# Gathered graph kernel: more columns picked on TensorE in five banks of 20 rows, scan masks and factors in PSUM

## The chip, the cores and the metric

One Trainium2 chip, one of its cores. The metric is the device time of one execution in microseconds (us); the kernel before takes 16053.67 us, the median of 3 runs (16048.67 to 16054.34). TensorE is called PE in the profile, its weight loads PEld, VectorE DVE, ScalarE ACT, GpSimd POOL and SyncE SP.

## The reference, cut to what matters

Four graph layers run one after the other on the same graph of 12500 nodes (16 numbers each) and 400000 edges, sorted by their end node. Each layer takes for every edge the row of its start node, makes a message of it, and sums the messages by end node. After each layer stands a residual and a layer norm.

```python
# layer 0: the edge's own 16x16 matrix from a small MLP over edge_attr
messages = einsum('ei,eio->eo', node_attr[src], (relu(edge_attr @ W1 + b1) @ W2 + b2).reshape(-1, 16, 16))
# layer 1: two graph convolutions
norm = dis[r] * ew * dis[c];  out = segment_sum(xw[r] * norm[:, None], c)
# layer 2: hyperbolic, the matrix by edge type (230 types)
msg_tan = einsum('ei,eio->eo', h_tan[src], rel_weight[etype]) + rel_emb[etype]
# layer 3: the matrix by edge type (90 types), times an attention term of start, edge and end
msg = einsum('ei,eio->eo', h[src], W_rel[rel_type]) * e;  h_out = segment_sum(msg, dst)
```

## The kernel before, in words

The edges lie as 128 partitions x 3125 columns. The kernel makes five **passes** over them (pass 0 for layer 0, passes 1 and 2 for the two convolutions of layer 1, pass 3 for layer 2, pass 4 for layer 3), each of 125 **chunks** of 25 columns: a loop of 25 iterations with 5 chunks each (`s` = 0 to 4). Every chunk goes through all engines, and buffers of 3 to 5 chunks let the engines run apart.

A chunk needs the table row of the start node of each of its 128 x 25 edges. Two ways lead there:

- **Gather.** POOL issues one indirect DMA per column (L637), 128 rows each, from the node table in DRAM into the tile `deep`. It waits only until the chunk's indices are loaded (L634).
- **Pick.** The last `PK[l]` columns of a chunk (11, 11, 4, 5 in passes 1 to 4) are picked out of the table on PE. The table (12500 rows = 125 groups of 100) lies in SBUF as 125 partitions x 100 rows, cut into `BK` = 4 banks of `JR` = 25 rows (`tparts`, two fp32r parts whose sum is the fp32 value). ACT makes a one-hot for each column and bank: the distance |code - partition| (L938 in passes 1 and 2, L988 in passes 3 and 4), then relu(1 - distance) into fp32r (L944, L994). PE multiplies one-hot by table, BK x 2 matmuls per column into one PSUM bank (L797, L855). DVE makes the selector of the row inside the bank (`sel`, L1254), multiplies PSUM by it (L1451; L1292 in passes 3 and 4) and reduces over the JR rows (L1442; L1275). So a group of columns costs DVE one product and one reduction over (columns x 16 x JR) elements, 17 instead of 16 in pass 4.

What follows in a chunk, by pass:

- Passes 1 and 2: DVE multiplies the rows by the edge weights (L1460), runs the segmented sum as one scan along the columns (L1229: `mask` x running + new, `mask` is 1 where an edge has the same end node as the one before), and copies the sums out to `msg` (L1237), which counts `chunks_done`. PE writes the picks of a chunk in four groups (3, 3, 3, 2 columns), by turns into PSUM banks 0 to 2 and 4 to 6. A group waits until DVE has multiplied the group before the last (`picks_free`). ACT writes a group's one-hots into `hot` as soon as PE has done that group of the chunk before (`picks`).
- Passes 3 and 4: after the picks, PE multiplies type one-hots by the table of matrices, 4 columns at a time (`QUADS`, seven per chunk, L869), and DVE multiplies and reduces each (L1292, L1275); then the norms (pass 3) or the attention factor (pass 4: L1647, L1650), and one scan (pass 3) or two (pass 4). A group waits until DVE has multiplied the last group in the same PSUM banks (`mats_wait`, `BANKS`). ACT makes the one-hots for the chunk ahead and copies the sums to `msg` (L980).
- The scan's mask is bf16 in SBUF, three buffers (`HOME`), written by ACT (L889) as the last thing of a chunk's one-hots.

SP loads and stores in the order load of chunk n, rows of codes and types for n-1, store of n-3 (for the codes and types a row is broadcast to 128 partitions). Its queue waits for `chunks_done` and `rows_used`.

Of the kernel before, what the change touches and what calls it, by code (L numbers as in the profile page):

```python
# [50 lines left out]
def build_gnn(nc, x, src, dst, attr, type230, type90, weight, w0a, b0a, w0b, b0b, root0,  # L51
# [106 lines left out]
    with ExitStack() as ctx:  # L158
# [493 lines left out]
        def _(pe):  # L652
# [181 lines left out]
            def relation_pass(l):  # L834
# [10 lines left out]
                with pe.Fori(0, IT) as it:  # L845
                    for s in range(S):
                        pe.wait_ge(poneh_ready, it * S + (hot_base(l) + s + 1))
                        for i, (t0, n) in enumerate(RGRP[l]):
# [834 lines left out]
```

## Time and profile before

| what | us |
|---|---|
| median of 3 runs | 16053.67 |
| span of the profiled execution | 16080.2 |
| POOL busy in it (74%), 11750 gathers at L637 | 11959.0 |
| DVE busy (79%) | 12672.3 |
| PE busy (77%), weight loads (70%) | 12414.4, 11204.4 |
| ACT busy (50%) | 8008.6 |
| chain that ended last: POOL L637 | 54% of the span |
| the same: issue | 20% of the span |

The profiled execution is one execution; its span is its own time and is 26.5 us above the median. The time before each instruction in which an engine stood idle is put down to what released it; "issue" is idle time in which the engine waited for nothing that the profile shows. POOL's gathers have such a gap before each of them. The passes lie in the span at 49.5 to 4001 (pass 0), 4183 to 6430 (1), 6611 to 8858 (2), 9040 to 12430 (3) and 12675 to 15892 us (4), counted from the first to the last gather of each.

### The profile page before, as it was taken

Reading aid. Unit: us, or ns where it says so; the run is one execution under the profiler, and the core shown is the slowest. Engines: PE = TensorE matmul, PEld = TensorE weight load, DVE = VectorE, ACT = ScalarE, POOL = GpSimd, SP = SyncE. Lnnn points to the kernel's source line nnn. Section 1 sums busy time; section 2 is a strip of 40 time slices with the busy share of each in tenths; the row PEclk is TensorE's granted clock in tenths of the full one; section 3 lists DMA queues with packets and bytes.
Section 4 is the critical chain, followed back from the end, with each engine's and each line's share of the span. In section 5 each row is a group of like instructions: output and inputs, shape, how many; then the busy total and the mean of one; then the engine's idle time right before and its main releaser. Section 6 shows DMA issues by size and latency. Waiting matters only on the chain.

```text
span 16080.2 us, 197886 instructions
## 1 busy us (share of the span) xinstructions
PE 12414.4 (77%) x62964; PEld 11204.4 (70%) x62964; DVE 12672.3 (79%) x13275; ACT 8008.6 (50%) x6941; POOL 11959.0 (74%) x12266
## 2 busy tenths in 40 slices
PE   6777777777599999599999488888888377777774
PEld 5555555555599998599999377777777376766764
DVE  7777777777577777477777589899989599999996
ACT  1111111111466666466666377777777255555552
POOL 6777777777777777677777677777777577777776
PEclk8888888888799999799999688898888577777776
DMA  1111111111122221122221122222222222222221
GB/s 37 28 27 27 28 28 27 28 28 26 33 40 39 40 39 37 28 40 39 40 39 38 37 48 50 50 51 50 50 47 48 44 61 62 63 60 63 61 62 37
DMA packets 811074, 675.53 MB, mean 42 GB/s; under 512 B 420924, under 2 KB 729500, under 8 KB 810500
## 3 DMA queue, kind: packets, MB, share of 16 engines
q1 hardware_dynamic: 419012, 545.90, 11.4%
q0 software_dynamic: 392000, 128.94, 9.3%
q8 instruction: 23, 0.38, 0.0%
q14 instruction: 39, 0.32, 0.0%
HBM read 507.78 MB, written 166.09 MB: 42 GB/s over the span
## 4 chain that ended last, share of the span: by engine, by line
POOL 57%; issue 20%; DVE 8%; DVEq 8%; PE 6%; DMA 1%; ACT 0%; POOLq 0%; SPq 0%; ACTq 0%
POOL deep L637 54%; DVE big L1292 6%; PE PS L855 5%; DVEq L1040 4%; DVEq L1297 3%; POOL deep L646 3%; DVE sml L1561 0%; DVEq L1232 0%; DVE acc L1229 0%; DMA wgt<-in_edge_weight 0%; DVEq L1286 0%; DVE sml L1553 0%; DVE acc L1566 0%; DVE sml L1554 0%; DVE sml L1558 0%
## 5 line engine op out<-in xcount | busy, mean ns | idle before, releaser
L637 POOL DMA_INDIRECT deep<-table,idx x11750 | 11475.0, 977 | 3824.8 <-issue 3579.0
L797 PE MATMUL PS<-tparts,hot 125*128 125x400 f32 x22000 | 4163.7, 350 | 482.7 <-DVE big L1451 305.4
L797 PEld LDWEIGHTS PS<-tparts,hot 125*128 125x128 f32 x22000 | 4078.7, 192 | 567.4 <-DVE big L1451 387.1
L1292 DVE TENSOR_TENSOR big<-PS,deep 128x768 f32<-128x768 f32 (+4 forms) x2750 | 2984.7, 1085 | 1082.2 <-DMA deep<-table,idx 515.5
L855 PE MATMUL PS<-tparts,rhot 125*128 125x426 f32 (+1 forms) x9000 | 2302.2, 428 | 527.7 <-DVE big L1292 293.8
L855 PEld LDWEIGHTS PS<-tparts,rhot 125*128 125x128 f32 x9000 | 2177.8, 246 | 616.3 <-DVE big L1292 320.7
L944 ACT ACTIVATE hot<-deep,ones_col 128x1536 fp32r<-128x1536 bf16 x1000 | 1447.6, 1472 | 1464.7 <-PE PS L797 1424.8
L754 PE MATMUL PS<-w0b_sb,big 128*128 128x256 f32 x6250 | 1826.1, 437 | 428.4 <-DVE big L1292 390.1
L754 PEld LDWEIGHTS PS<-w0b_sb,big 128*128 128x128 f32 x6250 | 1342.2, 222 | 933.7 <-DVE big L1292 475.0
L869 PE MATMUL PS<-wx,hot 115*128 115x272 f32 x12500 | 1726.1, 293 | 311.1 <-DVE big L1292 311.1
L1275 DVE TENSOR_REDUCE acc<-big 128x64 f32<-128x1024 f32 (+2 forms) x1875 | 1940.6, 1035 | 18.3
L869 PEld LDWEIGHTS PS<-wx,hot 115*128 115x128 f32 x12500 | 1615.0, 188 | 417.5 <-DVE big L1292 397.8
L1451 DVE TENSOR_TENSOR big<-PS,sel 128x1200 f32<-128x1200 f32 x1000 | 1303.8, 1304 | 732.1 <-PE PS L797 644.6
L869 PE MATMUL PS<-w,hot 90*128 90x256 f32 x6250 | 1240.2, 360 | 795.0 <-DVE big L1292 793.8
L904 ACT ACTIVATE big<-PS,b0a_sb 128x512 f32<-128x512 f32 x1000 | 582.8, 597 | 2457.7 <-PE PS L737 2457.7
L869 PEld LDWEIGHTS PS<-w,hot 90*128 90x128 f32 x6250 | 1089.5, 256 | 933.4 <-DVE big L1292 930.5
L1005 ACT ACTIVATE hot<-deep,ones_col 128x3072 fp32r<-128x3072 bf16 (+1 forms) x500 | 1144.7, 2290 | 667.5 <-PE PS L869 667.5
L938 ACT ACTIVATE deep<-wide,negbank 128x1408 bf16<-128x1408 f16 x1000 | 1389.6, 1460 | 78.1 <-DMA wide<-pick_codes 41.9
L1442 DVE TENSOR_REDUCE deep<-big 128x48 f32<-128x1200 f32 x1000 | 1292.1, 1292 | 18.3
L990 ACT ACTIVATE deep<-wide,negrel 128x3200 bf16<-128x3200 bf16 x375 | 1094.5, 2950 | 0.0
L980 ACT COPY msg<-acc 128x425 f32<-128x425 f32 (+1 forms) x250 | 357.5, 1430 | 1423.3 <-DVE acc L1229 1423.3
L1275 DVE TENSOR_REDUCE msg<-big 128x64 f32<-128x1088 f32 x875 | 1011.6, 1156 | 9.2
(281 smaller groups left out, 9713.7 us busy)
## 6 DMA issues: line engine op xcount, KB each, us to landing
wide<-edge_types SPq DMA_DIRECT2D x250, 800.0 KB, 6.1
deep<-table,idx POOLq DMA_INDIRECT x11750, 2.4
wide<-pick_codes SPq DMA_DIRECT2D x250, 352.0 KB, 3.5
running<-msg SPq DMA_DIRECT2D x250, 212.5 KB, 2.1
running<-msg SPq DMA_DIRECT2D x250, 200.0 KB, 2.0
running<-msg SPq DMA_DIRECT2D x125, 400.0 KB, 2.5
wide<-in_edge_attr SPq DMA_DIRECT2D x125, 200.0 KB, 2.5
tabo<-pick_codes SPq DMA_DIRECT2D x125, 160.0 KB, 4.6
```

Source lines behind the costliest of these rows:

```text
L637: pool.indirect_dma_start(g[:, j, 0:GW[l]], None, tab_dram[l][:, :], bass.IndirectOffsetOnAxis(ap=idx[:, s, j:j + 1], axis=0)).then_inc(ga ...
L754: last = pe.matmul(PS[:, b, (u % 2) * CC:(u % 2) * CC + CC], hsb[:, k % 2, u * P:u * P + P], w0b_sb[:, :], start=True, stop=True)
L797: last = pe.matmul(o, poneh[0:NQ, m, c], tparts[0:NQ, k, m * JC:m * JC + JC], start=m == 0 and k == 0, stop=m == BK - 1 and k == 1)
L855: last = pe.matmul(o, rhot[0:NQ, m, c], tparts[0:NQ, k, m * pc:m * pc + pc], start=m == 0 and k == 0, stop=m == BK - 1 and k == 1)
L869: last = pe.matmul(o, oneh[0:K, h, (t0 + u) * P:(t0 + u) * P + P], rhs, start=z == 0, stop=z == len(parts) - 1)
L938: last = act.activation(pdist[:, m, :], code[:, 0:NPK * P], ACT.Abs, bias=negbank[:, m:m + 1])
L944: act.activation(poneh[:, :, c], pdist[:, :, c], ACT.Relu, bias=ones_col[:, 0:1], scale=-1.0).then_inc(poneh_ready, 1)
L1005: act.activation(oneh[:, 0:halves, c], dist[:, 0:halves, c], ACT.Relu, bias=ones_col[:, 0:1], scale=-1.0).then_inc(oneh_ready, 1)
L1275: dve.tensor_reduce(to, products(j), AXX, ALU.add)
L1292: dve.tensor_tensor(products(j), matv(l, j, n), xs, ALU.mult).then_inc(mats_free, 1)
L1442: return dve.tensor_reduce(gatv(s, l)[:, CH - n + t0:CH - n + t0 + w, :], chosen[:, i % 2, 0:w], AXX, ALU.add)
L1451: dve.tensor_tensor(chosen[:, i % 2, 0:w], PS[:, b:b + w, 0:JC].rearrange("p t (c r) -> p t c r", r=JR), sel[:, t0:t0 + w].unsqueeze(2).to ...
```

## The change

One more column is picked in passes 1, 2 and 3 (12, 12, 5) and two more in pass 4 (7), so that 625 of the 11750 gathers go (1, 1, 1 and 2 for each of 125 chunks). The table is cut into 5 banks of 20 rows, so that a picked column takes 10 matmuls of 320 columns (340 in pass 4) instead of 8 of 400 (426). The groups of picks become 3, 3, 3, 3 (passes 1, 2), 3, 2 (pass 3) and 2, 2, 2, 1 (pass 4), with new PSUM banks in passes 3 and 4.

The mask moves to PSUM (fp32, bank 3 or 7) in the first four chunks of five in passes 1 and 2, and in all chunks of pass 4 (one buffer there). In those chunks of passes 1 and 2 ACT also copies the edge weights into the same bank; the attention factor of pass 4 is written to PSUM by DVE. In passes 1 and 2 ACT makes the mask ahead of a chunk's distances instead of behind its one-hots, and DVE waits for it ahead of `sel` instead of ahead of the scan; in pass 4 DVE waits for it ahead of the factor, and ACT waits for the scan of the chunk before.

```diff
-    PK = [0, 11, 11, 4, 5]
+    PK = [0, 12, 12, 5, 7]
-    BK, JR = 4, NJ // 4
+    BK, JR = 5, NJ // 5
-    GRP = [(0, 3), (3, 3), (6, 3), (9, 2)]
-    RGRP = [[], [], [], [(0, 4)], [(0, 3), (3, 2)]]
+    GRP = [(0, 3), (3, 3), (6, 3), (9, 3)]
+    RGRP = [[], [], [], [(0, 3), (3, 2)], [(0, 2), (2, 2), (4, 2), (6, 1)]]
-    BANKS = [[(2 * (k % 2), 2) for k in range(8)], None, None, [(4, 4)] + [(4 * (i % 2), 4) for i in range(6)] + [(3, 1)],
-             [(0, 3), (3, 2), (5, 2), (0, 2), (2, 2), (4, 2), (6, 2), (3, 2), (7, 1)]]
+    BANKS = [[(2 * (k % 2), 2) for k in range(8)], None, None, [(0, 3), (4, 2)] + [(4 * (i % 2), 4) for i in range(6)] + [(3, 1)],
+             [(0, 2), (2, 2), (4, 2), (6, 1)] + [(2 * (i % 3), 2) for i in range(6)] + [(6, 1)]]
...
+        DIST = max(CH * P, BK * NPK * P // 2)
-        deep = sb("deep", [P, 3200 + S * CH * 17])
+        deep = sb("deep", [P, DIST + S * CH * 17])
...
+        HALVES = [0, 0, 0, 2, 1]
+        hot = sb("hot", [P, max(BK * NPK * P, max(HALVES[l] * CH * P + BK * PK[l] * P for l in (3, 4)))], F32R)
...
-        rhot = sb("rhot", [P, BK, RPK * P], F32R)
-        rdist = Z.bitcast(BF16)[:, 0:RPK * BK * P].rearrange("p (m n) -> p m n", m=BK)
+        rdists = [(Z if l == 3 else late).bitcast(BF16)[:, 0:PK[l] * BK * P].rearrange("p (m n) -> p m n", m=BK) for l in (3, 4)]
...
-        def maskv(s):
-            return mask[:, HOME[s], :].rearrange("p (c t) -> p c t", t=CH + 1)
+        MASK_BANK = [[None] * 5, [3, 7, 3, 7, None], [3, 7, 3, 7, None], [None] * 5, [7] * 5]
+        FLATC = [17, 16, 16, 17, 16]
+        def mask_flat(l, s):
+            n, b = FLATC[l] * (CH + 1), MASK_BANK[l][s]
+            return mask[:, HOME[s], 0:n] if b is None else PS[:, b, 0:n]
+        def maskv(l, s):
+            return mask_flat(l, s).rearrange("p (c t) -> p c t", t=CH + 1)
+        def chunk_wgt(l, s):
+            b = MASK_BANK[l][s]
+            return wgt[:, s, :] if b is None else PS[:, b, 420:420 + CH]
+        def iota_jr(l, s):
+            b = MASK_BANK[l][s] if l in (1, 2) else None
+            return iota_f[:, 0:JR] if b is None else PS[:, b, 512 - JR:512]
+        fac_ps = PS[:, 7, 420:420 + CH]
...
             def run_mask(l, it, s):
-                act.wait_ge(chunks_done, it * S + (NCH * l + s + S - 1))
-                act.activation(maskv(s)[:, :, 1:CH + 1], bc_r(same[:, bass.ds(it * (S * CH) + CH * s, CH)], 17),
+                if l == 4:
+                    act.wait_ge(scanned, it * S + (NCH + s))
+                else:
+                    act.wait_ge(chunks_done, it * S + (NCH * l + s + S - 1))
+                if l in (1, 2) and MASK_BANK[l][s] is not None:
+                    act.sem_inc(act_steps, 1)
+                    act.wait_ge(loaded[s], it * (16 * LOADS[l]) + (ld_base(l) + 16 * LOADS[l]))
+                    act.copy(chunk_wgt(l, s), wgt[:, s, :])
+                act.activation(maskv(l, s)[:, :, 1:CH + 1], bc_r(same[:, bass.ds(it * (S * CH) + CH * s, CH)], FLATC[l]),
                                ACT.Identity).then_inc(masked, 1)
...
             def pick_digits(l):
+                act.wait_ge(ev["banks_set"], l)
                         act.wait_ge(rows_in[s], it * 16 + (row_base(l) + 16))
+                        run_mask(l, it, s)
                         code = rows_h[:, HOME[s], :]
...
-                        run_mask(l, it, s)
                         act.drain()
...
             def scans(l, it, s):
-                dve.wait_ge(masked, it * S + (NCH * l + s + 1))
+                if l in (0, 3):
+                    dve.wait_ge(masked, it * S + (NCH * l + s + 1))
...
-                    last = dve.tensor_tensor_scan(a, mask[:, HOME[s], 0:n], a, 0.0, ALU.mult, ALU.add)
+                    last = dve.tensor_tensor_scan(a, mask_flat(l, s), a, 0.0, ALU.mult, ALU.add)
...
                         chunk_in(l, it, s)
-                        nodes_of_bank(l, it, s, iota_jr)
+                        dve.wait_ge(masked, it * S + (NCH * l + s + 1))
+                        nodes_of_bank(l, it, s, iota_jr(l, s))
...
-                                               wgt[:, s, :].unsqueeze(2).to_broadcast([P, CH, C]), ALU.mult))
+                        then(dve.tensor_tensor(accv(s, l)[:, 1:CH + 1, :], gatv(s, l), bc_c(chunk_wgt(l, s)), ALU.mult))
...
                         if i == 1:
-                            dve.tensor_tensor(sml[:, 1, :], term[:, s, :], gatv(s, 4)[:, :, C], ALU.add)
+                            dve.wait_ge(masked, it * S + (NCH * 4 + s + 1))
+                            dve.tensor_tensor(fac_ps, term[:, s, :], gatv(s, 4)[:, :, C], ALU.add)
                     matrices(4, it, s, C, whole_term)
-                    then(dve.tensor_tensor(m[:, :, 0:C], m[:, :, C:2 * C], bc_c(sml[:, 1, :]), ALU.mult))
+                    then(dve.tensor_tensor(m[:, :, 0:C], m[:, :, C:2 * C], bc_c(fac_ps), ALU.mult))
```

## Rows read from the trace of the kernel before

**Rows 1.** Windows, passes 1, 3, 4: length, busy PE, PEld, DVE, ACT, POOL; granted clock.

```profile
4182.64:6430.46 2247.82, 2082.20 (x11000) 2039.59 (x11000) 1694.55 (x1620) 1474.32 (x1125) 1714.79 (x1750) 0.97 0.20 39
...
9039.98:12430.20 3390.22, 2756.14 (x16368) 2617.63 (x16368) 3025.92 (x3834) 2552.10 (x1865) 2590.55 (x2625) 0.88 0.23 50
12674.80:15892.20 3217.40, 2414.27 (x11201) 2221.86 (x11202) 2897.72 (x2977) 1710.71 (x1248) 2455.77 (x2500) 0.71 0.28 62
```

**Rows 2.** Timeline of POOL in pass 1: start, us, what, [idle before].

```profile
4252.01 0.95 POOL L637 DMA_INDIRECT deep<-table,idx  x1 [0.31 <-issue]
...
4264.52 0.94 POOL L637 DMA_INDIRECT deep<-table,idx  x1 [0.30 <-issue]
4265.77 1.27 POOL L637 DMA_INDIRECT deep<-table,idx  x1 [0.31 <-issue]
```

**Rows 3.** DVE's waits in 4400:6400, 9350:12400, 12700:15850: us, times, longest.

```profile
DVE acc L1460 <- DMA deep<-table,idx: 100.7, 79, 1.7
...
DVE big L1292 <- PE PS L855: 76.1, 89, 1.0
...
DVE big L1292 <- DMA deep<-table,idx: 46.6, 27, 3.3
```

**Rows 4.** Timeline of DVE in pass 1, one chunk.

```profile
4245.41 0.99 DVE L1451 TENSOR_TENSOR big<-PS,sel 128x800 f32<-128x800 f32 x1 [0.19 <-PE PS L797]
4246.32 2.45 DVE L1442 TENSOR_REDUCE deep<-big 128x48 f32<-128x1200 f32 x2
...
4252.94 1.41 DVE L1451 TENSOR_TENSOR big<-PS,sel 128x1200 f32<-128x1200 f32 x1 [0.19 <-issue]
...
4261.98 0.99 DVE L1451 TENSOR_TENSOR big<-PS,sel 128x800 f32<-128x800 f32 x1 [0.19 <-PE PS L797]
```

**Rows 5.** Timeline of PE: one chunk of pass 1; runs of pass 3.

```profile
4254.41 16.26 PE L797 MATMUL PS<-tparts,hot 125*128 125x400 f32 x88 [0.32 <-DVE big L1451]
...
10818.80 6.38 PE L869 MATMUL PS<-wx,hot 115*128 115x272 f32 x48 [0.84 <-DVE big L1292]
...
10832.10 8.74 PE L855 MATMUL PS<-tparts,rhot 125*128 125x400 f32 x32 [2.33 <-DVE big L1292]
```

**Rows 6.** Timeline of ACT, one chunk of pass 1, one of pass 3.

```profile
4247.09 5.56 ACT L938 ACTIVATE deep<-wide,negbank 128x1408 bf16<-128x1408 f16 x4
...
10819.48 2.57 ACT L988 ACTIVATE late<-tabo,negbank 128x512 bf16<-128x512 f16 x4 [1.45 <-DMA wide<-edge_types]
10821.96 5.81 ACT L990 ACTIVATE deep<-wide,negrel 128x3200 bf16<-128x3200 bf16 x2
10827.92 2.01 ACT L994 ACTIVATE rhot<-late,ones_col 128x2048 fp32r<-128x2048 bf16 x1 [0.15 <-issue]
```

**Rows 7.** Timeline of DVE in pass 3, the picks of one chunk.

```profile
10813.81 1.82 DVE L1292 TENSOR_TENSOR big<-PS,sel 128x1600 f32<-128x1600 f32 x1 [0.61 <-PE PS L855]
...
10817.46 1.28 DVE L1292 TENSOR_TENSOR big<-PS,deep 128x1088 f32<-128x1088 f32 x1
```

**Rows 8.** Timeline of DVE in pass 4, the picks of one chunk.

```profile
14114.46 1.49 DVE L1292 TENSOR_TENSOR big<-PS,sel 128x1275 f32<-128x1275 f32 x1 [0.31 <-PE PS L855]
14116.11 1.04 DVE L1292 TENSOR_TENSOR big<-PS,sel 128x850 f32<-128x850 f32 x1 [0.16 <-issue]
14117.07 2.59 DVE L1275 TENSOR_REDUCE deep<-big 128x51 f32<-128x1275 f32 x2
14119.57 1.22 DVE L1292 TENSOR_TENSOR big<-PS,deep 128x1024 f32<-128x1024 f32 x1
```

**Rows 9.** Groups by line and shape, 9350:12400 and 12700:15850: busy us, mean ns.

```profile
L1576 DVE TENSOR_TENSOR big<-msg 128x400 f32<-128x400 f32 x112 | 64.5, 576 | 8.4
...
L1229 DVE TENSOR_TENSOR_SCAN acc<-mask,acc 128x416 f32<-128x416 bf16 x244 | 237.5, 1015 | 12.6
...
L1292 DVE TENSOR_TENSOR big<-PS,deep 128x256 f32<-128x256 f32 x122 | 51.8, 425 | 17.9
L1275 DVE TENSOR_REDUCE acc<-big 128x16 f32<-128x256 f32 x122 | 51.4, 422 | 9.0
```

More of the change, by code:

```diff
@@ L211, in build_gnn, with type_hots, pick_hots @@
         sml = sb("sml", [P, 12, CH])
-        hot = sb("hot", [P, 2 * CH * P], F32R)
+        HALVES = [0, 0, 0, 2, 1]
+        hot = sb("hot", [P, max(BK * NPK * P, max(HALVES[l] * CH * P + BK * PK[l] * P for l in (3, 4)))], F32R)
         poneh = hot[:, 0:BK * NPK * P].rearrange("p (m n) -> p m n", m=BK)
-        oneh = hot[:, :].rearrange("p (h n) -> p h n", h=2)
+        def type_hots(l):
+            return hot[:, 0:HALVES[l] * CH * P].rearrange("p (h n) -> p h n", h=HALVES[l])
+        def pick_hots(l):
+            c0 = HALVES[l] * CH * P
+            return hot[:, c0:c0 + BK * PK[l] * P].rearrange("p (m n) -> p m n", m=BK)
         dst_now = wide[:, 3 * CH * P // 2 - TILES:3 * CH * P // 2]
@@ L298, in build_gnn @@
         scanned = sem("scanned")
+        act_steps = sem("act_steps")
         term_ready = sem("term_ready")
@@ L868, in relation_pass @@
                                     rhs = tab[0:K, k, h, :] if l == 3 else tab[0:K, k, :]
-                                    last = pe.matmul(o, oneh[0:K, h, (t0 + u) * P:(t0 + u) * P + P], rhs,
+                                    last = pe.matmul(o, type_hots(l)[0:K, h, (t0 + u) * P:(t0 + u) * P + P], rhs,
                                                      start=z == 0, stop=z == len(parts) - 1)
@@ L985, in one_hots @@
                 w = PK[l] * P
+                rdist, rhot, oneh = rdists[l - 3], pick_hots(l), type_hots(l)
                 act.wait_ge(rows_in[s], it * 32 + (row_base(l) + 32))
                 for m in range(BK):
-                    act.activation(rdist[:, m, 0:w], rcodes[:, HOME[s], 0:w], ACT.Abs, bias=negbank[:, m:m + 1])
+                    act.activation(rdist[:, m, :], rcodes[:, HOME[s], 0:w], ACT.Abs, bias=negbank[:, m:m + 1])
                 for h in range(halves):
@@ L993, in one_hots @@
                 act.wait_ge(mats, it * (S * ng) + (o0 + ng * s - ng + NPG[l]))
-                act.activation(rhot[:, :, 0:w], rdist[:, :, 0:w], ACT.Relu, bias=ones_col[:, 0:1], scale=-1.0).then_inc(poneh_ready, 1)
+                act.activation(rhot, rdist, ACT.Relu, bias=ones_col[:, 0:1], scale=-1.0).then_inc(poneh_ready, 1)
                 for b, (t0, n) in enumerate(HALF):
@@ L1024, in _ @@
             root_of("ln_in", na[0:NQ, 3, :], na[0:NQ, 2, :], "ln_out", 3)
+            act.wait_ge(ev["banks_set"], 3)
             for s in range(S):
@@ L1224, in scans @@
                 W = CW[l]
-                dve.wait_ge(masked, it * S + (NCH * l + s + 1))
-                for c0 in range(0, W, 17 if W == 17 else C):
-                    n = min(17 if W == 17 else C, W - c0) * (CH + 1)
-                    a = acc[:, HOME[s], c0 * (CH + 1):c0 * (CH + 1) + n]
-                    last = dve.tensor_tensor_scan(a, mask[:, HOME[s], 0:n], a, 0.0, ALU.mult, ALU.add)
+                if l in (0, 3):
+                    dve.wait_ge(masked, it * S + (NCH * l + s + 1))
+                n = FLATC[l] * (CH + 1)
+                for c0 in range(0, W * (CH + 1), n):
+                    a = acc[:, HOME[s], c0:c0 + n]
+                    last = dve.tensor_tensor_scan(a, mask_flat(l, s), a, 0.0, ALU.mult, ALU.add)
                 if l >= 3:
@@ L1437, in gcn_pass @@
                 y = PICKED.index(l)
-                then(dve.tensor_copy(iota_jr, iota_f[:, 0:JR]))
+                for s in range(2):
+                    dve.memset(maskv(l, s)[:, :, 0], 0.0)
+                    dve.tensor_copy(iota_jr(l, s), iota_f[:, 0:JR])
+                dve.drain()
+                dve.sem_inc(ev["banks_set"], 1)
                 def pick_sum(s, i):
@@ L1637, in _ @@
             table_parts(4)
+            dve.memset(maskv(4, 0)[:, :, 0], 0.0)
+            dve.drain()
+            dve.sem_inc(ev["banks_set"], 1)
             with dve.Fori(0, IT) as it:
```

16 lines of the change are left out of this document (7 added, 9 removed).

## The prediction

> **What bounds the kernel now.** I read the busy table by pass first [rows 1]. Passes 1, 3 and 4 stand there; pass 2 repeats pass 1 (2247.17 us). Divided by 125 chunks they give 17.98, 27.12 and 25.74 us a chunk; divided by the gathers in them (1750, 2625, 2500), 1.284, 1.292 and 1.287 us a gather. Then the timeline of POOL [rows 2]: ten gathers from 4252.01 to 4264.52 come 1.251 us apart, 0.95 busy and 0.30 idle that nothing outside explains. So a chunk of 14, 21 and 20 gathers needs 17.51, 26.27 and 25.02 us when nothing disturbs it, and POOL issues without a pause: the chain that ended last, 54% POOL L637 and 20% issue, is this. The 0.47, 0.85 and 0.72 us that are left per chunk are gathers that last longer, as the 1.27 us one in [rows 2]; it lies over DVE's weight product and scan.
>
> But the shares hide how close the others are. DVE is busy for 2897.72 of 3217.40 us in pass 4 and PE for 2082.20 of 2247.82 in pass 1 [rows 1]. DVE's waits say the same [rows 3]: in pass 4 it waits for gathers 46.6 us in 3150 us (122 chunks), 0.38 us a chunk; in pass 3 it never waits for one, only for PE's picks (76.1 us in 112 chunks, 0.68); in pass 1 it waits 100.7 us in 111 chunks, 0.9 each. So a chunk that costs POOL 1.25 us less can win no more than these waits before another chain is late, and the same edit makes those chains longer. I work out each.
>
> **Passes 1 and 2.** Removed: one gather a chunk. POOL would need 13 x 1.251 = 16.26, and 0.09 for the fifth chunk whose mask stays in SBUF: 16.35.
>
> PE: 120 matmuls of 320 columns instead of 88 of 400. [Rows 5] give 16.26 us for 88 of 400 and 6.38 for 48 of 272; less some 0.3 us of restart and tail in each run that is 0.181 and 0.127 us. On the line between them 320 columns take 0.147; without that deduction, 0.153. So 17.6 us of matmuls a chunk (18.3 at the upper end) where 88 x 0.181 = 15.9 were.
>
> The loop through DVE: in [rows 4] the product of the last group starts at 4245.41 and that of the next chunk at 4261.98, so PE and DVE alone turn in 16.57, inside the 17.98 of the gathers. From 4245.41 to the end of the next chunk's first product (4252.94 + 1.41 = 4254.35) it is DVE's, 8.94 us; then PE, which needs the banks of that product, runs the last two groups, 4254.41 to 4261.98. After: DVE's product of the last group grows from 800 to 960 elements (+0.17), the two sums go from 2000 to 1920 (-0.08), `sel` from 275 to 240 (-0.04), the first product from 1200 to 960 (-0.25): 8.74. PE's part is 60 x 0.147 + 0.3 = 9.1 instead of 7.57. Together 17.85, beside 17.6 for PE's own work: two chains that close at nearly the same length. I take 18.0 (17.6 to 18.4): as long as the gathers needed.
>
> ACT: five distances of 1536 instead of four of 1408 (5.56 us [rows 6]) is 5.56 x 5 x 1536 / (4 x 1408) = 7.6, and a group's relu of 1920 elements about 1.9 (2048 took 2.01). The mask moves ahead of them and waits for the chunk two before, so behind this wait stand the distances, the first one-hot and PE's next chunk. That chunk's sums are copied 6.7 us after its last product (8.94 less `sel`, the first product and their gaps). Then 0.7 for weights and mask, 7.6, 0.2 and 1.9: 17.1, against a period of 18.0. It stays hidden by 0.9 us; without that cover its excess is paid in full. POOL waits for loads from here on, which costs nothing.
>
> A pass also starts with DVE about a chunk behind, because its first rows have to be gathered (17.5 us). Now DVE wins most of this back, 16.57 against 17.98 a chunk; a chain of 18.0 doesn't. I take 15 us, between 0 and 17.5. Each pass: 125 x 0.02 + 15 = 17; both +35 (from -60, PE at 17.6 and the start won back, to +140).
>
> **Pass 3.** The picked elements stay 1600 (5 x 16 x 20), but in two groups. Picks take DVE 10813.81 to 10817.46, 3.65 us [rows 7]; a second group adds a product and a reduction, 0.15 us of start-up each (850 elements in 1.04, 1275 in 1.49 [rows 8] leave 0.15 at none), and a gap of 0.16, less the overlap of 0.08: about +0.35. DVE's own chunk is 27.12 less the wait for PE. Of those 0.68 us about 0.19 is the handover that any product has [rows 4], so 26.6 own; after, 26.95. POOL would need 20 x 1.251 + 0.85 = 25.87: not the bound.
>
> Does the wait for PE go? Its picks now start at 10832.10, when DVE frees the banks, and ACT's one-hot is ready at 10829.93 [rows 5, 6]. After, the banks come free one product earlier, but ACT makes five distances of 640 (4 x 512 took 2.57; 3200 elements about 3.8) and a relu of 3200 (2048 took 2.01; 3.0): 2.2 us later, 10832.1 again. Then 50 matmuls of 320 columns where 32 of 400 took 8.74; at the same mix of clocks 50 x 0.273 x 0.8 = 10.9. The second group would be 1.1 us late for DVE; this loop spans two chunks, so 0.5 each: 27.4. If PE keeps its full clock there is no wait, 26.95; if all is slow, 27.7. I take 27.4: 0.28 x 125 = +35 (-20 to +75).
>
> **Pass 4.** Removed: two gathers, POOL down to 18 x 1.251 = 22.52. DVE's picks: 7 x 17 x 20 = 2380 elements for 2125, in four groups for two. Now 14114.46 to 14119.57, 5.11 us [rows 8]. Added: 255 elements in products and again in sums at 1.05 ns, 0.54; two more products and two more reductions at 0.15, 0.60; two more gaps of 0.16, less two overlaps of 0.08: 0.16. Together +1.30. The seven quads, the weighting and both scans stay. DVE's own chunk is 25.74 - 0.38 = 25.36; after, 26.66, with nothing to hide under. So DVE is the bound and POOL, 4 us shorter, is idle: +0.92 x 125 = +115.
>
> What could shrink this is the PSUM operand, which no row shows for a scan. The scan takes 1015 ns for 416 elements, 2.1 ns each; a product with two SBUF inputs takes 576 for 400, 1.04 each [rows 9]. If the two SBUF inputs were why, the two scans would win 0.86 us a chunk; the product row says they are not. A product from PSUM of 256 elements takes 425 ns and a reduction from SBUF 422 [rows 9], so the other end is a few ns of loss. I take 0.
>
> The Trainium skill, "Perfetto Trace Analysis", section "Optimizing Scalar/DVE Operations", puts DVE's access overhead at some 60 ns on SBUF and 125 on PSUM, which speaks against this edit. By it three DVE operations a chunk in pass 4 and two in four of five chunks of passes 1 and 2 would add about 50 us (estimate from that page). The 3 ns between the last two rows of [rows 9] do not bear that out.
>
> The new waits: DVE's for the mask ahead of the factor in pass 4, behind which the rest of its chunk stands, is met early, since ACT, busy 1710.71 of 3217.40 us [rows 1], writes the mask right behind the copy of the sums while DVE still picks. That the first chunks wait for DVE to have set up the banks is a few us at most.
>
> **Sum.** 35 + 35 + 115 = +185 us; passes 0 and the ends stay. On the profiled execution, 16080.2, that is 16265; the median stands 26.5 lower, 16053.7, so I predict 16240.
>
> **Rivals.**
> - Faster: passes 1 and 2 follow the gathers. Place: PE's picks. If 320 columns take 0.136 us or less (16.35 / 120) and DVE's half shrinks with them, they run at 16.35: 2 x 125 x 1.63 = -405, with +150 from passes 3 and 4, 15800. For: the gathers are what ends now. Against: 272 columns already take 0.127. 7%.
> - Gathers stay the bound in all four: 16.35, 25.87 and 22.52 a chunk give -405, -155 and -400, 15095. For: 54% and 20% of the chain; against: DVE's 25.36 in pass 4 before anything is added. 3%. The Trainium skill, "SBUF — State Buffer", section "Who interferes with whom", says that a VectorE instruction with two SBUF inputs contends with a GpSimd instruction that reads SBUF; the 1.27 us gather of [rows 2] agrees. By that rule alone the masks in PSUM give POOL back 0.47 and 0.72 us a chunk, which is inside this case.
> - No change: the scans gain 0.8 us in pass 4 and the loops of passes 1 and 2 come out at 17.6: 16065. 10%.
> - Much slower: PE at half clock. Pass 4 is granted 0.71 now [rows 1], between the levels of 1.2 and 2.4 GHz. If its 70 pick matmuls of 340 columns run at 1.2 GHz (0.28 us, 20 us a chunk), DVE gets the last groups some 2.7 us late: +340, and pass 3 at 27.7 +40: 16600. For: PE idles between quads. Against: the picks run in one piece, behind which the clock has come back. 10%.
>
> The forecast holds 70%, with 16110 to 16350 as its own range. The 80% range is 16060 to 16410: it takes in half of the no-change case and stops short of the half clock. A measurement of this kernel can tell 0.2%, 32 us, from no change. Faster 10%, same 10%, slower 80%.
>
> **What would show it.** Right: POOL's gathers stand 11125 times at 0.95 us, now with idle time that ends with loads; PE in passes 1 and 2 without pauses and at a clock near 1; DVE's picks in pass 4 at 6.4 us and DVE with no wait for gathers; passes of about 18.0, 27.4 and 26.7 us a chunk. Wrong: POOL still issuing without a pause, matmuls of 320 columns under 0.14 us, scans well under 1 us, or DVE in pass 4 below 26 us a chunk.

## The result, and the profile after

The changed kernel takes 16260.32 us (median of 4 runs, 16247.47 to 16296.08) where the kernel before, on the same chip, takes 16054.01 (4 runs, 16048.67 to 16062.07): ratio 1.0134, 95% interval 1.0121 to 1.0146. It is slower by 1.3%, inside the forecast's own range and 20 us above the forecast. The profiled execution, the slowest of the four runs, has a span of 16294.3 us, 214.1 more than that of before.

The page after, its busy totals, the chain by line and the gathers' group:

```profile
PE 13251.1 (81%) x76965; PEld 12105.5 (74%) x76965; DVE 12516.4 (77%) x14036; ACT 9525.0 (58%) x7641; POOL 11113.8 (68%) x11641
...
POOL deep L666 18%; PE PS L826 17%; DVEq L1337 10%; DVE big L1332 10%; PE PS L884 4%; DVEq L1079 4%; POOL deep L675 3%; DVE big L1496 3%; DVE acc L1269 2%; DMA wide<-edge_types 2%; ACT deep L1028 2%; DVE deep L1486 1%; DVEq L1272 1%; DVEq L1501 1%; PE PS L898 1%
...
L666 POOL DMA_INDIRECT deep<-table,idx x11125 | 10630.2, 956 | 4720.5 <-issue 3350.4
```

The gathers were 54% of the chain that ended last; now they are 18%, and TensorE's picks of passes 1 and 2 (L826) stand beside them. POOL idles 4720.5 us, of which only 3350.4 is the gap before each gather (11125 x 0.30): the rest is waiting.

To see where the 214 us came from, I cut each pass from its first gather to the first gather of node rows behind it, which comes when the last chunk is stored (one row for each of passes 1 to 4; columns as in [rows 1]). Before:

```profile
4182.64:6437.73 2255.09, 2082.82 (x11001) 2040.09 (x11002) 1699.29 (x1625) 1474.32 (x1125) 1714.79 (x1750) 0.97 0.20 39
6610.85:8865.50 2254.65, 2082.17 (x11001) 2039.62 (x11002) 1699.01 (x1625) 1474.27 (x1125) 1714.16 (x1751) 0.97 0.21 39
9039.98:12477.72 3437.74, 2780.03 (x16502) 2639.89 (x16503) 3064.88 (x3892) 2566.56 (x1878) 2590.56 (x2625) 0.88 0.22 49
12674.81:15921.28 3246.47, 2424.41 (x11250) 2230.50 (x11250) 2923.88 (x3000) 1713.59 (x1250) 2455.76 (x2500) 0.71 0.28 61
```

After:

```profile
4173.13:6453.28 2280.15, 2235.99 (x15001) 2203.16 (x15002) 1547.88 (x1626) 1903.47 (x1350) 1538.15 (x1625) 0.99 0.19 40
6627.27:8908.28 2281.01, 2235.97 (x15001) 2203.24 (x15002) 1548.02 (x1626) 1903.42 (x1350) 1538.11 (x1625) 0.99 0.19 40
9082.37:12579.44 3497.07, 2909.97 (x18754) 2785.41 (x18755) 3090.72 (x4143) 2827.64 (x2003) 2435.89 (x2500) 0.89 0.21 49
12776.07:16135.62 3359.55, 2825.71 (x15000) 2656.68 (x15000) 3044.69 (x3500) 2113.12 (x1375) 2127.29 (x2251) 0.78 0.25 61
```

Passes 1 to 4 grew by 25.1, 26.4, 59.3 and 113.1 us; pass 0, whose code is the same, is 10.5 shorter (among the profiled executions of this case it varied from 3955 to 3976). PE fills 2235.99 of 2280.15 us in pass 1, at a granted clock of 0.99, almost all of it at the 2.4 GHz level. POOL's column, busy time and count, gives the mean gather: 1714.79 / 1750 = 0.980 us in pass 1 before, 1538.15 / 1625 = 0.947 after.

Who waits for whom, in pass 1 (4400 to 6350), pass 3 (9400 to 12450) and pass 4 (12850 to 15980); total us, times, longest; these answer to [rows 3]:

```profile
PE PS L826 <- DVE big L1496: 13.0, 25, 0.6
...
DVE big L1496 <- PE PS L826: 506.4, 287, 2.4
...
ACT PS L924 <- DVE msg L1277: 232.0, 86, 3.2
...
POOL deep L666 <- DMA wgt<-in_edge_weight: 221.4, 107, 2.7
...
PE PS L884 <- ACT hot L1032: 180.9, 96, 3.2
...
DVE big L1332 <- PE PS L898: 68.1, 133, 1.7
DVE big L1332 <- PE PS L884: 44.3, 75, 1.2
...
DVE big L1332 <- PE PS L884: 12.2, 44, 0.6
...
POOL deep L666 <- DMA term<-edge_term: 488.4, 110, 4.9
```

In all three POOL now waits for loads (in pass 3 259.6 us, for the indices), and DVE waits for no gather in any. In pass 1 PE waits for nearly nothing and the others in the end for it: DVE stands 506.4 us before picks, PE 13.0 before DVE, so that PE's own stream sets the pass and not the loop through DVE. In pass 4 DVE waits for nobody worth naming. In pass 3 there are two waits where there was one: for the picks (L884), and for the first matrix group behind them (L898).

PE in two chunks of pass 1, then DVE's picks of one chunk of pass 4 with the first matrix product behind them, and the group of its scans in pass 4, 12850 to 15980 (these answer to [rows 5], [rows 8] and [rows 9]):

```profile
4249.70 37.62 PE L826 MATMUL PS<-tparts,hot 125*128 125x320 f32 x251
4288.01 2.17 PE L826 MATMUL PS<-tparts,hot 125*128 125x320 f32 x13 [0.69 <-DVE big L1496]
...
14134.24 0.87 DVE L1332 TENSOR_TENSOR big<-PS,sel 128x680 f32<-128x680 f32 x1 [0.31 <-PE PS L884]
...
14140.60 1.21 DVE L1332 TENSOR_TENSOR big<-PS,deep 128x1024 f32<-128x1024 f32 x1
...
L1269 DVE TENSOR_TENSOR_SCAN acc<-PS,acc 128x416 f32<-128x416 f32 x236 | 228.7, 1010 | 8.7
```

251 matmuls run without a pause at 37.62 / 251 = 0.150 us. The picks take 14140.60 - 14134.24 = 6.36 us where 5.11 stood. A scan with its mask in PSUM takes 1010 ns on the mean, beside 1015 with the mask in SBUF.

### The profile page after: what moved, and what is told of

It reads as the page before. It is cut to its first block, busy times and chain, and to the rows that moved or that the text cites. A ratio compares the mean times of both kernels' runs of the same rounds, so it can differ in the third digit from the quotient of the medians.

```text
span 16294.3 us, 228125 instructions
## 1 busy us (share of the span) xinstructions
PE 13251.1 (81%) x76965; PEld 12105.5 (74%) x76965; DVE 12516.4 (77%) x14036; ACT 9525.0 (58%) x7641; POOL 11113.8 (68%) x11641
## 4 chain that ended last, share of the span: by engine, by line
PE 22%; DVE 22%; POOL 21%; DVEq 17%; issue 10%; ACT 4%; DMA 2%; SPq 1%; ACTq 0%; POOLq 0%
POOL deep L666 18%; PE PS L826 17%; DVEq L1337 10%; DVE big L1332 10%; PE PS L884 4%; DVEq L1079 4%; POOL deep L675 3%; DVE big L1496 3%; DVE acc L1269 2%; DMA wide<-edge_types 2%; ACT deep L1028 2%; DVE deep L1486 1%; DVEq L1272 1%; DVEq L1501 1%; PE PS L898 1%
## 5 line engine op out<-in xcount | busy, mean ns | idle before, releaser
L666 POOL DMA_INDIRECT deep<-table,idx x11125 | 10630.2, 956 | 4720.5 <-issue 3350.4
L826 PE MATMUL PS<-tparts,hot 125*128 125x320 f32 x30000 | 4470.7, 310 | 228.1 <-ACT hot L982 183.6
L826 PEld LDWEIGHTS PS<-tparts,hot 125*128 125x128 f32 x30000 | 4405.4, 189 | 293.3 <-issue 184.8
L884 PE MATMUL PS<-tparts,hot 125*128 125x340 f32 (+1 forms) x15000 | 2761.3, 352 | 451.0 <-ACT hot L1032 443.9
L884 PEld LDWEIGHTS PS<-tparts,hot 125*128 125x128 f32 x15000 | 2695.2, 221 | 512.2 <-issue 269.1
L1496 DVE TENSOR_TENSOR big<-PS,sel 128x960 f32<-128x960 f32 x1000 | 1157.4, 1157 | 1267.2 <-PE PS L826 1203.5
L898 PE MATMUL PS<-wx,hot 115*128 115x272 f32 x12500 | 1745.9, 297 | 319.8 <-DVE big L1332 314.1
L898 PEld LDWEIGHTS PS<-wx,hot 115*128 115x128 f32 x12500 | 1642.4, 194 | 418.6 <-DVE big L1332 408.5
L976 ACT ACTIVATE deep<-wide,negbank 128x1536 bf16<-128x1536 f16 x1250 | 1857.2, 1561 | 0.0
L982 ACT ACTIVATE hot<-deep,ones_col 128x1920 fp32r<-128x1920 bf16 x1000 | 1816.1, 1887 | 38.2 <-PE PS L826 2.1
L898 PE MATMUL PS<-w,hot 90*128 90x256 f32 x6250 | 1242.3, 368 | 499.9 <-DVE big L1332 498.0
L898 PEld LDWEIGHTS PS<-w,hot 90*128 90x128 f32 x6250 | 1106.8, 264 | 632.6 <-DVE big L1332 629.7
L1026 ACT ACTIVATE late<-tabo,negbank 128x640 bf16<-128x640 f16 (+1 forms) x1250 | 1060.6, 923 | 252.9 <-DMA wide<-edge_types 233.5
L1486 DVE TENSOR_REDUCE deep<-big 128x48 f32<-128x960 f32 x1000 | 1145.6, 1146 | 18.3
```

Source lines behind the costliest of these rows:

```text
L666: pool.indirect_dma_start(g[:, j, 0:GW[l]], None, tab_dram[l][:, :], bass.IndirectOffsetOnAxis(ap=idx[:, s, j:j + 1], axis=0)).then_inc(ga ...
L826: last = pe.matmul(o, poneh[0:NQ, m, c], tparts[0:NQ, k, m * JC:m * JC + JC], start=m == 0 and k == 0, stop=m == BK - 1 and k == 1)
L884: last = pe.matmul(o, pick_hots(l)[0:NQ, m, c], tparts[0:NQ, k, m * pc:m * pc + pc], start=m == 0 and k == 0, stop=m == BK - 1 and k == 1)
L898: last = pe.matmul(o, type_hots(l)[0:K, h, (t0 + u) * P:(t0 + u) * P + P], rhs, start=z == 0, stop=z == len(parts) - 1)
L976: last = act.activation(pdist[:, m, :], code[:, 0:NPK * P], ACT.Abs, bias=negbank[:, m:m + 1])
L982: act.activation(poneh[:, :, c], pdist[:, :, c], ACT.Relu, bias=ones_col[:, 0:1], scale=-1.0).then_inc(poneh_ready, 1)
```

## Experiments

Each kernel was timed against the kernel before on the same chip, in the same rounds. E1 to E5 start from the changed kernel.

**E1: masks back in SBUF.**

```diff
-        MASK_BANK = [[None] * 5, [3, 7, 3, 7, None], [3, 7, 3, 7, None], [None] * 5, [7] * 5]
...
-        fac_ps = PS[:, 7, 420:420 + CH]
+        MASK_BANK = [[None] * 5 for _ in range(5)]
...
+        fac_ps = sml[:, 1, :]
```

> The changed kernel with run mask, edge weights and factor back in SBUF (the picks stay 12, 12, 5, 7 over five banks). My theory: TensorE's stream sets passes 1 and 2 and VectorE sets pass 4, and no gather is waited for, so what the masks' place saves the gathers is worth nothing: 16260 us, within 30; the mean gather of passes 1 and 2 rises from 0.946 back to about 0.98 us. Rival A (a PSUM operand costs VectorE or ScalarE time on the path): faster, 16150 to 16220. Rival B (the masks' place does save time, and the picks cost more than the whole loss): slower, 16300 or more, by up to 125 x 0.6 us in each of passes 1, 2 and 4.

16253.52 us (4 runs; before 16051.86), ratio 1.013 (1.0113 to 1.0147): the same as the changed kernel. Passes 1 and 4:

```profile
4168.65:6448.34 2279.69, 2235.34 (x15001) 2202.51 (x15002) 1548.11 (x1626) 1892.15 (x1250) 1569.30 (x1626) 0.99 0.20 40
...
12736.98:16093.13 3356.15, 2828.00 (x15000) 2658.91 (x15000) 3040.24 (x3500) 2116.38 (x1375) 2242.51 (x2250) 0.78 0.26 61
```

The mean gather rises again, to 0.965 us (1569.30 / 1626) in pass 1, short of the 0.98 expected, and from 0.945 to 0.997 in pass 4, and the passes keep their lengths. So all of the loss is the picks', with their banks and groups, and the masks' place is worth nothing beside them.

**E2: masks in PSUM with the picks of before.**

```diff
-    PK = [0, 12, 12, 5, 7]
-    BK, JR = 5, NJ // 5
+    PK = [0, 11, 11, 4, 5]
+    BK, JR = 4, NJ // 4
...
```

The groups of picks go back as well; pass 4's banks leave bank 7 to the mask.

> The other half alone: masks, weights and factor in PSUM, but the picks of the kernel before (four banks of 25 rows, 11, 11, 4, 5 columns). Theory: in the kernel before the gathers of passes 1 and 2 are stretched by VectorE's SBUF operands (17.98 us a chunk for 14 gathers), and unstretched they would take 17.5; so passes 1 and 2 fall by up to 0.4 us x 125 each, pass 4 by at most 0.4 x 125, and the time is 15900 to 16000. Rival (gathers bind nowhere any more, or PSUM operands cost as much as they save): 16040 to 16070, as the kernel before.

15912.84 us (4 runs; before 16051.86), ratio 0.9913 (0.9897 to 0.993). Passes 1, 3 and 4:

```profile
4167.32:6372.45 2205.13, 2043.41 (x11001) 2001.47 (x11002) 1695.88 (x1626) 1453.72 (x1225) 1664.89 (x1750) 0.99 0.20 40
...
8924.55:12357.40 3432.85, 2770.78 (x16506) 2630.13 (x16506) 3064.04 (x3892) 2563.31 (x1878) 2585.92 (x2625) 0.89 0.22 49
12554.63:15750.52 3195.89, 2431.65 (x11250) 2193.47 (x11250) 2920.87 (x3000) 1699.84 (x1250) 2361.78 (x2500) 0.74 0.28 62
```

The gathers of passes 1 and 4 shorten to 0.951 and 0.945 us, passes 1 and 2 by 50 us each, pass 4 by 51, and pass 3, whose mask did not move, by 5. The two halves of the change pull against each other: one saves 0.9% alone; the other loses 1.3% and takes the saving with it. The Trainium skill, "SBUF — State Buffer", section "Who interferes with whom", says that a VectorE instruction with two SBUF inputs contends with a GpSimd instruction that reads SBUF. The trace agrees: with one of the two inputs in PSUM the mean gather is 0.03 to 0.04 us shorter. The difference is all in long gathers, as the shortest, the median and the longest (ns) of pass 4 show, before and in E2:

```profile
L637 POOL DMA_INDIRECT deep<-table,idx x2448: 940/947/1734, 12699.8 to 15849.9; - x189
L666 POOL DMA_INDIRECT deep<-table,idx x2402: 940/944/1038, 12599.6 to 15599.6; - x185
```

Before, 159 of these last over 1050 ns, and each of them overlaps a scan; in E2 none does. In pass 1 of E2 (4200 to 6300) 23 are left, 22 of them over the scan of a fifth chunk, whose mask stays in SBUF.

**E3: half of the pick matmuls in passes 1 and 2.** The kernel leaves out the low part of the table there.

```diff
-                                    for k in range(2):
+                                    for k in range(1):
...
```

> The changed kernel with one of the two parts of the table in the picks of passes 1 and 2 (the low part of the table's split is left out): TensorE does 60 matmuls of 320 columns a chunk there and not 120. Theory (TensorE's stream of 120 x 0.147 = 17.6 us is the bound of passes 1 and 2): they fall to the next bound, 13 gathers x 1.25 = 16.3 us, or ScalarE's chain of some 16.5 to 17.1: 1.0 to 1.7 us x 125 x 2 less, 15850 to 16000. Rival (VectorE's loop of waits for picks and ScalarE's mask binds, TensorE only follows): the period stays 17.7 to 18.0 and the time 16200 to 16260.

15794.79 us (4 runs), ratio 0.9846 (0.983 to 0.9863). Pass 1, and two of its waits:

```profile
4167.34:6216.06 2048.72, 1388.99 (x7501) 1329.52 (x7502) 1544.31 (x1626) 1902.45 (x1350) 1546.56 (x1626) 0.86 0.22 45
```

```profile
DVE acc L1505 <- DMA deep<-table,idx: 140.8, 96, 2.8
...
POOL deep L666 <- issue: 424.5, 1393, 0.3
```

The pass falls to 2048.72 / 125 = 16.39 us a chunk, the 13 gathers: POOL waits for nothing but its own gap, and DVE for gathers again. So PE's work held the pass at 18.04; DVE and ACT, with the same work as after, keep up with 16.3. E3 halves PE's part of the loop through DVE too and can't tell the two apart; PE's 13.0 us of waits for DVE in the changed kernel do.

**E4: one scan of two in pass 4.** The kernel leaves out the running sum of half of the columns.

```diff
-                for c0 in range(0, W * (CH + 1), n):
+                for c0 in range(0, n if l == 4 else W * (CH + 1), n):
```

> The changed kernel with one of the two scans of pass 4 (the running sum of half of the columns is left out): VectorE has some 1.0 us a chunk less in pass 4 alone. Theory (VectorE's own 26.66 us a chunk is pass 4's bound): pass 4 falls by 0.9 to 1.0 x 125 = 110 to 128 us, to 16130 to 16150. Rival (gathers, loads or TensorE set it): less than 40 us.

16142.34 us (4 runs), ratio 1.0053 (1.0036 to 1.007). Passes 3 and 4:

```profile
9081.78:12541.14 3459.36, 2889.55 (x18754) 2765.59 (x18755) 3088.23 (x4143) 2828.48 (x2003) 2447.62 (x2501) 0.89 0.22 50
12737.78:15983.37 3245.59, 2773.49 (x15000) 2627.57 (x15000) 2929.59 (x3375) 2116.51 (x1375) 2127.95 (x2250) 0.79 0.27 63
```

Pass 4 gets back 3359.55 - 3245.59 = 114 us for 115 us less of busy DVE (3044.69 to 2929.59). DVE's own chunk is the bound there, within 1 us. Pass 3 has the code of the changed kernel and takes 3459.36 here, 3463 and 3459 in E1 and E3: the profiled execution of after, 3497, is long by 34 to 39 us.

**E5: the picks' one-hots first, passes 3 and 4.** The forecast put pass 3's loss down to DVE's second group of picks and to ScalarE's late one-hots; this takes away the lateness.

```diff
+                act.drain()
+                act.wait_ge(mats, it * (S * ng) + (o0 + ng * s - ng + NPG[l]))
+                act.activation(rhot, rdist, ACT.Relu, bias=ones_col[:, 0:1], scale=-1.0).then_inc(poneh_ready, 1)
                 for h in range(halves):
                     last = act.activation(dist[:, h, :], rows_b[:, HOME[s], :], ACT.Abs, bias=negrel[:, h:h + 1])
                 last.then_inc(rows_used, 1)
                 act.drain()
-                act.wait_ge(mats, it * (S * ng) + (o0 + ng * s - ng + NPG[l]))
-                act.activation(rhot, rdist, ACT.Relu, bias=ones_col[:, 0:1], scale=-1.0).then_inc(poneh_ready, 1)
```

> The changed kernel with ScalarE's order turned in passes 3 and 4: it builds the picks' one-hots before the distances of the types, so the picks' one-hots are ready some 4 to 6 us earlier in the chunk. Theory (in pass 3 TensorE gets the pick one-hots late, and the half clock after that wait keeps it late): pass 3 falls from 3460 to 3500 us to 3400 to 3430, the rest is unchanged: 16190 to 16225. Rival A (VectorE's own 26.95 us a chunk is all of pass 3): less than 15 us, 16245 to 16275. Rival B (the types' one-hots, now later, become what TensorE waits for): slower, 16280 or more.

16458.23 us (4 runs; before 16046.91), ratio 1.0257 (1.024 to 1.0274): slower than the changed kernel by 1.2%, all of it in pass 3 (3664.10 us; passes 1, 2 and 4 as after). My theory fell. Rival B had the sign but not the reason: PE waits for ScalarE nowhere in pass 3 now. Its timeline, the changed kernel first:

```profile
10808.01 10.02 PE L884 MATMUL PS<-tparts,hot 125*128 125x320 f32 x50 [2.27 <-ACT hot L1032]
10817.87 10.67 PE L898 MATMUL PS<-wx,hot 115*128 115x272 f32 x80
```

E5, PE and then DVE:

```profile
10811.97 7.49 PE L884 MATMUL PS<-tparts,hot 125*128 125x320 f32 x50
10823.86 6.31 PE L898 MATMUL PS<-wx,hot 115*128 115x272 f32 x36 [4.40 <-DVE big L1333]
```

```profile
10822.64 1.16 DVE L1333 TENSOR_TENSOR big<-PS,sel 128x960 f32<-128x960 f32 x1 [0.19 <-issue]
...
10827.69 1.29 DVE L1333 TENSOR_TENSOR big<-PS,deep 128x1088 f32<-128x1088 f32 x1 [0.95 <-PE PS L898]
10829.70 1.29 DVE L1333 TENSOR_TENSOR big<-PS,deep 128x1088 f32<-128x1088 f32 x1 [0.72 <-PE PS L898]
```

PE does the 50 pick matmuls at once and quickly (7.49 us instead of 10.02), and then stands 4.40 us: the chunk's first matrix group needs banks 0 to 3, and the picks' first group lies in 0 to 2 until DVE has multiplied it (10823.80). From there PE, which has just idled, does 36 matmuls in 6.31 us, 0.175 each, where the changed kernel does 80 in 10.67, 0.133; the granted clock of these 6.31 us is 0.73, in the changed kernel's 10.67 it is 1.00, 2.4 GHz. DVE waits 0.95 us for the first matrix group and 0.72 for the second, 1.7 in all; on the mean it waits 2.2 us a chunk for matrices (244.3 us in 110 chunks), where in E4 it waits 0.7 for picks and matrices together (79.8 in 112). The copies that carry a chunk's last sums to the next, one a chunk (L1274; L1273 in the changed kernel), come 29.0 us apart on the mean, 27.3 in E4. So a new theory: two groups of picks, (0, 3) and (4, 2), lie in both halves of PSUM, and no matrix group can be made ready while DVE works on picks. One group in banks 4 to 7, as before the change, leaves 0 to 3 free.

**E6 and E7: five banks with fewer picks; and the picks' one-hots first.**

```diff
-    PK = [0, 12, 12, 5, 7]
...
-    RGRP = [[], [], [], [(0, 3), (3, 2)], [(0, 2), (2, 2), (4, 2), (6, 1)]]
+    PK = [0, 11, 11, 4, 6]
...
+    RGRP = [[], [], [], [(0, 4)], [(0, 3), (3, 3)]]
...
```

The groups of passes 1 and 2 go back to 3, 3, 3, 2, pass 3's picks to banks 4 to 7, and pass 4's stand in banks 0 to 2 and 3 to 5. E7 has E5's edit besides.

> Five banks of 20 rows and the masks in PSUM, with picks 11, 11, 4, 6 in place of 12, 12, 5, 7. Theory: passes 1 and 2 go to 14 gathers x 1.256 = 17.58 us a chunk (stages of 2205 us); pass 3 to VectorE's own, 26.6 of before less 4 x 80 elements x 2 x 1.04 ns = 25.9, or 21 gathers = 26.4; pass 4 to 25.0 to 25.4 (26.2 less one pick and two groups): 15800 to 15880, below the kernel with the masks alone (15913). Rival (five banks make a chunk's picks dearer on TensorE or ScalarE than four, so that pass 3 stays at 27.1): 15900 to 15960.

> As the kernel with five banks and picks 11, 11, 4, 6, with the picks' one-hots built first in passes 3 and 4. If ScalarE's late one-hots hold pass 3, it is 30 to 80 us below that kernel; if VectorE or the 21 gathers (26.4 us a chunk) do, within 15 us of it; if the types' one-hots then come late, above it.

E6: 15910.81 us (4 runs; before 16046.91), ratio 0.9917 (0.99 to 0.9933). E7: 15903.68 (4 runs), 0.9912 (0.9895 to 0.9928). Passes 1, 3 and 4 of E6, then pass 3 of E7, and POOL's only wait in pass 3 of E6 (9250 to 12250):

```profile
4177.65:6380.88 2203.23, 2070.38 (x13751) 2019.40 (x13752) 1460.62 (x1626) 1769.80 (x1350) 1662.84 (x1750) 0.99 0.18 40
...
8931.64:12322.28 3390.64, 2719.56 (x17503) 2588.36 (x17504) 2981.89 (x3892) 2694.30 (x2003) 2553.67 (x2625) 0.90 0.21 50
12519.22:15749.33 3230.11, 2542.87 (x13750) 2378.51 (x13750) 2897.39 (x3000) 1988.20 (x1375) 2242.82 (x2375) 0.76 0.26 63
```

```profile
8925.48:12319.52 3394.04, 2726.71 (x17506) 2593.60 (x17506) 2984.80 (x3893) 2708.28 (x2003) 2555.86 (x2626) 0.90 0.21 50
```

```profile
POOL deep L666 <- issue: 715.8, 2349, 0.3
```

E6 stands in the rival's range, but not by the rival's reason: pass 3 does not stay at 27.1 us a chunk; it loses 69 us against E4's 3459.36 by picking one column less, with one gather more. My theory's times were too short all the same. Pass 3, worked out at 25.9 to 26.4 us a chunk, comes 26.8 apart: POOL issues without a pause there, and with pass 3's mask in SBUF its mean gather is 0.973 us (2553.67 / 2625), so that 21 with their gaps are the 26.8. Pass 4 came out above my 25.0 to 25.4 too, at 25.6. And the order that cost 200 us with two groups costs 3 with one in pass 3; E7 is the second of its three cases, within 15 us. That fits the banks, but group and fifth pick changed together.

**E8: 5 picks in pass 4** (`PK = [0, 11, 11, 4, 5]`, groups of 3 and 2, else E6).

> Five banks, masks in PSUM, picks 11, 11, 4, 5: as the kernel with 11, 11, 4, 6 in passes 1 to 3 (2203, 2203 and 3391 us), and one pick fewer in pass 4. Theory (pass 4 is then bound by 20 gathers x 1.256 = 25.1 us and no longer by VectorE): pass 4 falls from 3230 to 3175 to 3200 us, as in the kernel with four banks and the same 5 picks (3196): 15870 to 15885. Rival (VectorE still sets pass 4 and gets 0.7 us a chunk less): 15820 to 15840.

15826.01 us (4 runs; before 16047.00), ratio 0.9863 (0.9847 to 0.988). The time fell below the theory's range, into the rival's. Pass 4, and the waits for and of gathers in it (12600 to 15600):

```profile
12514.57:15664.64 3150.07, 2352.84 (x12500) 2201.70 (x12500) 2814.53 (x3000) 1848.04 (x1375) 2361.04 (x2501) 0.76 0.26 63
```

```profile
POOL deep L666 <- issue: 732.0, 2402, 0.3
DVE big L1332 <- DMA deep<-table,idx: 58.3, 42, 2.9
```

It falls by 80 us, 0.64 a chunk: DVE still was the bound in E6 and becomes just shorter than the gathers (carried copies 24.98 us apart, 20 gathers at 1.25). So the bound is the theory's, POOL without a pause and DVE waiting for gathers, and the rival hit the time for another reason. The theory's time went wrong by taking E2's pass 4 (3196 us) for what 20 gathers need: there the carried copies come 25.35 us apart and DVE waits for no gather, so that DVE was the bound. This kernel beats both. Beside E2, with the same picks from four banks, it shows that five banks of 20 rows gain by themselves: 40 us in pass 3 and 46 in pass 4, where DVE has 82 and 106 us less to do. What loses in the changed kernel is the added columns, with the groups that they need.

**E9: the 4 picks of pass 3 in both halves of PSUM** (from E7).

```diff
-    RGRP = [[], [], [], [(0, 4)], [(0, 3), (3, 3)]]
+    RGRP = [[], [], [], [(0, 2), (2, 2)], [(0, 3), (3, 3)]]
-    BANKS = [..., [(4, 4)] + [(4 * (i % 2), 4) for i in range(6)] + [(3, 1)],
+    BANKS = [..., [(0, 2), (4, 2)] + [(4 * (i % 2), 4) for i in range(6)] + [(3, 1)],
```

> The kernel with picks 11, 11, 4, 6 and the picks' one-hots first, with pass 3's 4 picks in two groups of 2, in banks 0 and 1 and banks 4 and 5, where one group stood in banks 4 to 7. Theory (pass 3 loses in the changed kernel because two groups of picks occupy both halves of PSUM, so that no matrix group can be made ready while VectorE works on the picks): pass 3 rises from 3394 us by 1 to 2 us a chunk, to 3520 to 3640, and VectorE waits some 1.8 us for the first matrix group of a chunk; the time 16030 to 16150. Rival (the fifth pick's work on ScalarE and TensorE is what costs): one more group of VectorE, 15 to 40 us, 15915 to 15945.

16140.41 us (4 runs; before 16047.00), ratio 1.0056 (1.004 to 1.0073). Pass 3 and DVE's wait in it (9250 to 12250):

```profile
8925.03:12556.39 3631.36, 2705.83 (x17506) 2589.43 (x17506) 3012.67 (x4143) 2704.14 (x2003) 2575.03 (x2626) 0.89 0.19 47
```

```profile
DVE big L1333 <- PE PS L898: 274.4, 208, 1.9
```

3631 instead of 3394 us, 1.9 a chunk, with no pick and no ScalarE work added; the busy DVE grows by 28 us only (2984.80 to 3012.67). The rival falls, and the new theory holds in the trace, as PE's first matrices of a chunk show:

```profile
10823.96 6.26 PE L898 MATMUL PS<-wx,hot 115*128 115x272 f32 x26 [5.71 <-DVE big L1333]
```

PE idles 5.71 us until DVE has multiplied the picks, and the granted clock of the 6.04 us behind that is 0.50, the 1.2 GHz level, at 6.26 / 26 = 0.241 us a matmul: part of the 1.9 us is the late start, part the clock. PE stands over 1 us between picks and matrices in 123 of 124 chunks of E9's pass 3, in 122 of 123 of E5's, and in none of before, E2, E6, E7, E8 and E10, which have the picks in one half. Two groups in one half were not run.

**E10: E8 with the masks in SBUF** (the edit of E1).

> The kernel with five banks and picks 11, 11, 4, 5, with mask, weights and factor back in SBUF. Theory (the place of the masks is worth time exactly where gathers are the bound, and there they are, at 17.51 and 25.00 us a chunk): passes 1 and 2 go back to some 17.9 us a chunk and pass 4 to 25.5 to 25.7, 0.4 x 125 x 2 and 0.5 to 0.7 x 125 more: 15980 to 16020. Rival (five banks alone made this kernel faster, and the masks matter as little as with picks 12, 12, 5, 7): 15825 to 15860.

16066.21 us (10 runs; before, on that chip, 16076.98 in 13), ratio 0.999 (0.9981 to 1.0), where E8 has 0.9863: the masks' place alone is worth 1.3%, some 200 us, a little more than the 162 to 188 worked out for it (the time lies above its range; the kernel before takes 30 us more on this chip than on E8's). Pass 4:

```profile
12652.61:15911.18 3258.57, 2380.13 (x12500) 2233.29 (x12500) 2809.33 (x3000) 1853.70 (x1375) 2469.20 (x2500) 0.75 0.25 61
```

The mean gather is 0.988 us (2469.20 / 2500), 0.944 in E8, and the pass 108 us longer. The same edit was worth nothing in E1, where gathers wait for others.

## Why the prediction was right

- **Passes 1 and 2, +17 each: +25.1 and +26.4.** PE was the bound, as the working had it: 0.150 us a matmul beside 0.147, carried copies 18.04 us apart beside 18.0. Those 0.04 more a chunk are 5 us; the rest is the pass's start, some 18 us where I took 15. Of the two chains that I put near it, E3 shows that ScalarE's, with the same work, takes no more than 16.3 us where I had 17.1. DVE's loop at 17.85 contains PE's own picks and shrinks with them.
- **Pass 3, +35: +59 in the profiled execution, +21 to +25 in E1, E3 and E4 with the same code.** Both terms of the sum are in the trace of E4: the busy DVE is 23 us longer than before (3064.88 to 3088.23), and DVE waits 0.5 us a chunk for picks (56.0 us in 112), a wait that E5 removes. What the working did not have at all is that the second group occupies the other half of PSUM, so that the first matrix group has to run behind DVE's picks (E9); taking the lateness away (E5) therefore cost 200 us more. In most chunks of the changed kernel ScalarE's lateness hides this: PE, held up, does picks and matrix groups in one piece, without the idle time ahead of the matrices. How many chunks do not was not forecast and decides between +22 and +59, so that +35 lies between them is luck.
- **Pass 4, +115: +113.1.** Picks 6.36 us where 6.41 was worked out (5.11 + 1.30), no wait for gathers, carried copies 26.64 us apart where I had 26.66; E4 shows that DVE's time there is the pass's time one for one.
- **PSUM operands at nothing.** E1 bears it out for the sum. For DVE's own time in pass 4: the scan takes 1010 ns with its mask in PSUM and 1013 in E1, the product with the factor 951 and 956. The 50 us (an estimate) that the Trainium skill, "Perfetto Trace Analysis", section "Optimizing Scalar/DVE Operations", would make of it did not appear.
- **The sum, +185: +206 by the medians, +214 between the profiles.** Pass 0 varies by 20 us between executions on its own, so the difference isn't to be read more closely than that.
- Where I priced the gathers' recovered time at nothing, the reason was that they no longer bind. E2 and E10 show the price where they do.

## To carry to other kernels

Offloading from the bound pays only down to the next chain: work out every chain's own length per step, and stop where they meet (of the numbers run here at 11, 11, 4 and 5 picks, not at 12, 12, 5 and 7). Two edits that each look like relief can cancel: test them apart, because relief for an engine that the other edit has taken off the path is worth nothing. When a result is produced in groups into a double buffer, count which halves the groups occupy: one that takes both halves shuts out the producer of the next step, and an earlier start of that work makes it worse.

## What was not expected of the hardware

- An engine that starts earlier can make the pass longer. In E5 PE's picks no longer wait 2.27 us for ScalarE, and pass 3 rose by 205 us (3664.10 against E4's 3459.36): PE idles behind the picks instead, and its matmuls after that come 0.175 us apart and not 0.133, at a granted clock of 0.73 instead of 1.00.
- In pass 3 executions of the same code differ by 34 to 39 us. DVE's waits for matrix groups hold it: 68.1 us, 133 times, in the profiled execution of after, and in E4's, in the same window,

```profile
DVE big L1332 <- PE PS L898: 23.8, 111, 0.3
```

  The chunks come 27.6 and 27.3 us apart. The excess lies in one stretch of after, 20 chunks in a row from 11719 to 12270 that run as E5 does, 29.0 us apart: PE waits for ScalarE hardly at all there and for DVE in every chunk (11750 to 12240):

```profile
PE PS L898 <- DVE big L1332: 90.8, 50, 4.6
PE PS L884 <- ACT hot L1032: 4.3, 8, 0.7
```

  In all, PE stands over 1 us between picks and matrices in 38 of 123 chunks of this execution, and in 19 to 24 of E1, E3 and E4. What puts chunks into the one or the other isn't settled.
- Gathers differ by 0.03 to 0.05 us on the mean with the place of another engine's operands, and over 1750 to 2500 gathers a pass that is 50 to 110 us.
